# A two-sequence transformer block: the second sequence's first norm moved beside the first one's attention heads

**Trace summary.** The page is one execution under the profiler, slowest core; times in us unless marked ns, Lnnn a source line. Parts: engine busy times, 40 slices in busy tenths (PEclk is TensorE's granted clock), DMA queues, the critical chain, the costliest instruction groups (busy, mean ns, idle before and its releaser), DMA issues.

```text
span 2992.2 us, 56314 instructions; the slowest of 8 cores (2915.2 to 2992.2 us)
## 1 busy us (share of the span) xinstructions
PE 2791.5 (93%) x17892; PEld 1578.7 (53%) x17892; DVE 1513.3 (51%) x3496; ACT 1025.8 (34%) x2081; POOL 215.2 (7%) x641
## 2 busy tenths in 40 slices
PE   3699999999998989898759999999999989999999
PEld 2466666666664444443226666666666644444443
DVE  3355666666667534233212556666666665443111
ACT  3354544444444311102110554444444443211000
POOL 0011111111001000000000111100110100000000
PEclk9899999999999999999879999999999999999999
DMA  9853444443215686779992222321221157877453
GB/s 221 182 82 64 80 65 72 64 59 54 38 24 154 153 206 175 191 179 217 199 151 46 40 42 38 54 38 26 47 34 35 29 149 149 210 175 210 130 130 119
DMA packets 286971, 324.19 MB, mean 108 GB/s; under 512 B 212448, under 2 KB 212576, under 8 KB 274400
## 3 DMA queue, kind: packets, MB, share of 16 engines
q1 hardware_dynamic: 246816, 184.71, 29.6%
q0 software_dynamic: 16832, 68.76, 14.4%
q10 hardware_dynamic: 23040, 67.12, 6.9%
HBM read 271.83 MB, written 83.89 MB: 119 GB/s over the span
## 4 chain that ended last, share of the span: by engine, by line
PE 80%; DMA 10%; SPq 4%; DVE 3%; issue 2%; ACT 1%; DVEq 0%; POOL 0%; ACTq 0%; POOLq 0%
PE pp L883 28%; PE pp L879 14%; PE pp L806 12%; PE pp L824 9%; PE pz L922 7%; PE ps L935 6%; SPq L398 2%; DMA zTt<-xm0t 2%; DMA dx0t<-x2d 1%; SPq L289 1%; DMA xnTt<-xn3t 1%; PE pz L847 1%; PE pp L832 1%; PE pp L827 1%; DMA cx2t<-x2d 1%
## 5 line engine op out<-in xcount | busy, mean ns | idle before, releaser
L879 PE MATMUL pp<-wvt,xnTt 128*128 128x256 bf16 x4096 | 521.7, 277 | 76.3 <-DMA xnTt<-xn0t 37.2
L824 PE MATMUL pp<-wft,zTt 128*128 128x512 bf16 x2048 | 473.7, 385 | 63.3 <-DVE dx0t L615 52.3
L883 PE MATMUL pp<-xnTt,wqt 128*128 128x512 bf16 x2048 | 518.7, 380 | 5.3 <-DMA wqt<-wq 5.3
L883 PE MATMUL pp<-xnTt,wkt 128*128 128x512 bf16 x2048 | 516.4, 379 | 0.0
L879 PEld LDWEIGHTS pp<-wvt,xnTt 128*128 128x128 bf16 x4096 | 403.8, 99 | 152.6 <-issue 81.2
L806 PE MATMUL pp<-wot,zTt 128*128 128x512 bf16 x2048 | 462.2, 381 | 12.6 <-DMA zTt<-zr1tt 6.5
L824 PEld LDWEIGHTS pp<-wft,zTt 128*128 128x128 bf16 x2048 | 202.1, 99 | 299.0 <-issue 79.5
L806 PEld LDWEIGHTS pp<-wot,zTt 128*128 128x128 bf16 x2048 | 198.6, 98 | 240.9 <-issue 20.2
L883 PEld LDWEIGHTS pp<-xnTt,wqt 128*128 128x128 bf16 x2048 | 199.5, 98 | 187.7 <-issue 7.7
L883 PEld LDWEIGHTS pp<-xnTt,wkt 128*128 128x128 bf16 x2048 | 198.5, 98 | 183.8 <-issue 0.2
L763 DVE TENSOR_SCALAR sp1t<-ps 128x512 f32<-128x512 f32 (+3 forms) x384 | 220.8, 575 | 116.0 <-PE ps L935 98.2
(11 more groups left out here) (159 smaller groups left out, 2867.4 us busy)
## 6 DMA issues: line engine op xcount, KB each, us to landing
wvt<-wv POOLq DMA_DIRECT2D x16, 1024.0 KB, 9.2
wqt<-wq POOLq DMA_DIRECT2D x32, 512.0 KB, 5.6
wkt<-wk POOLq DMA_DIRECT2D x32, 512.0 KB, 7.2
wot<-wobd SPq DMA_DIRECT2D x8, 2048.0 KB, 7.9
x2d<-x2r0t ACTq DMA_DIRECT2D x16, 1024.0 KB, 6.4
x2d<-x2r1t ACTq DMA_DIRECT2D x16, 1024.0 KB, 7.7
wft<-wfbd SPq DMA_DIRECT2D x8, 2048.0 KB, 10.6
wobd<-wo POOLq DMA_DIRECT2D x16, 512.0 KB, 7.7
```

Source lines behind the costliest of these rows:

```text
L824: e.matmul(pp[:, :], B["zT"][:, z:z + 128], B["wf"][:, og * 8192 + dc * 512:og * 8192 + (dc + 1) * 512], start=(dc == 0), stop=False)
L879: r = e.matmul(pp[:, 0:256], B["xnT"][:, o:o + 128], B["wv"][:, dc * 256:(dc + 1) * 256], start=(dc == 0), stop=(dc == NDC - 1))
L883: r = e.matmul(pp[:, :], B["w" + kind][:, dc * DH:(dc + 1) * DH], B["xnT"][:, o:o + 512], start=(dc == 0), stop=(dc == NDC - 1))
```

**Old kernel.**

| what | value |
|---|---|
| three timed runs, median | 2983.19 us (2956.05 to 2998.52) |
| the profiled execution's own time | 2993.71 us |
| its span (slowest core, core 5) | 2992.2 us |
| spans of all cores | 2915.2 to 2992.2 us |
| second slowest core (core 6) | 2949.1 us |
| TensorE busy, core 5 | 2791.5 us (93%) |
| VectorE / ScalarE / GpSimd busy, core 5 | 1513.3 / 1025.8 / 215.2 us |
| mean granted TensorE clock, cores | 0.975 to 0.986 |

**Task.**

```python
x = x + attn(layernorm(x), Wq, Wk, Wv, Wo)        # x: (16, 2048, 2048) f32, 16 heads of 128
x = x + ffn(layernorm(x), W, b, lora_A, lora_B, gate_w, gate_b)
# attn: scores = clip(q k^T / sqrt(128), -1024, 1024) + ALiBi + causal mask; softmax; z v; @ Wo^T
# ffn:  x @ W^T + b + the gated top-2 of 8 rank-16 LoRA updates
```

**Modification.** The first sequence's norm at the start is transposed on TensorE into the score banks, and VectorE and ScalarE copy the transposes out. The second sequence's first norm is spread over the first eight heads of the first sequence, one of 16 row tiles every 15 score spans: load, statistics, scale, DMA transpose, and a store to a DRAM tensor xr, from which four quarters are loaded into xnT during stage C. The Wo and W quarters go on GpSimd's queue, in four pieces each. Stage C has eight residual chunk buffers in place of four. The removed functions are next_norm_out and wait_first; the waits of wo and wf count four pieces.

```diff
-ST_AT = {64 + 18 + _j * 43 // 16: _j for _j in range(NT)}
-XL_AT = {17 + _j * 43 // 16: _j for _j in range(NT)}
-TA_AT = {22 + _j * 43 // 16: _j for _j in range(NT)}
...
+NX_LOAD = {15 * _j: _j for _j in range(NT)}
+NX_STAT = {15 * _j + 6 + _k: (_j, _k) for _j in range(NT) for _k in range(4)}
+NX_RSTD = {15 * _j + 11: _j for _j in range(NT)}
+NX_NORM = {15 * _j + 12 + _k: (_j, _k) for _j in range(NT) for _k in range(4)}
+NX_TURN = {15 * _j + 17: _j for _j in range(NT)}
+NX_SAVE = {15 * _j + 22: _j for _j in range(NT)}
...
-            [(f"xq{i}", D, F32) for i in range(2)] + [(f"dx{i}", 512, F32) for i in range(4)]
-            + [(f"nb{i}", D, BF16) for i in range(2)]))
+            [("Zp0", 4096, BF16), ("xq0", D, F32), ("Zp1", 4096, BF16), ("xq1", D, F32),
+             ("Zp2", 4096, BF16), ("na0", D, BF16), ("na1", D, BF16),
+             ("Zp3", 4096, BF16), ("nt0", D, BF16), ("nt1", D, BF16)],
+            [("Zc", NDC * 512, BF16)] + [(f"dx{i}", 512, F32) for i in range(8)]))
...
+        B["ptp"] = [t.bitcast(BF16) for t in B["ps"]]
...
-    for i in range(4):
+    for i in range(NT):
+        if i >= 4:
+            e.wait_ge(S["ap"], i - 3)
         load_x(i)
-    for i in range(NT):
-        e.wait_ge(S["ap"], i + 1)
-        e.dma_start(transposed_out(B["xnT"], i), B[f"xn{i % 4}"][:, :],
-                    transpose=True).then_inc(S[f"xt{i % 4}"], 16)
-        if i + 4 < NT:
-            load_x(i + 4)
...
-        for h in range(NH - 2):
-            for g in range(4):
+        for t in range(NSP + LAG):
+            if t in Z_DONE:
...
                 z_transpose(s, h, g)
-        if s == 0:
-            e.wait_ge(S["wob"], 256)
-        z_transpose(s, NH - 2, 0)
-        load_wo(s, 0)
-        z_transpose(s, NH - 2, 1)
...
+            if s == 0 and t in NX_LOAD:
+                j = NX_LOAD[t]
+                e.wait_ge(S["ap"], 16 if j < 2 else 16 + j - 1)
+                e.dma_start(B[f"xq{j % 2}"][:, :], D_["x"].ap()[1][j]).then_inc(S[f"xq{j % 2}"], 16)
+            if s == 0 and t in NX_TURN:
+                j = NX_TURN[t]
+                e.wait_ge(S["ap"], 16 + j + 1)
+                if j >= 2:
+                    e.wait_ge(S[f"xs{j % 2}"], 16 * (j // 2))
+                e.dma_start(B[f"nt{j % 2}"][:, :].rearrange("p (c t) -> p c t", t=128),
+                            B[f"na{j % 2}"][:, :], transpose=True).then_inc(S[f"xt{j % 2}"], 16)
+            if s == 0 and t in NX_SAVE:
+                j = NX_SAVE[t]
+                e.wait_ge(S[f"xt{j % 2}"], 16 * (j // 2 + 1))
+                e.dma_start(D_["xr"].ap()[j // 4].rearrange("p (c t) -> p c t", t=512)
+                            [:, :, j % 4 * 128:(j % 4 + 1) * 128],
+                            B[f"nt{j % 2}"][:, :].rearrange("p (c t) -> p c t", t=128)
+                            ).then_inc(S[f"xs{j % 2}"], 16)
+            if t == SPAN0[NH - 1]:
+                for b in range(4):
+                    load_residual(s, b)
+            if t in B_DONE:
+                load_residual(s, B_DONE[t] + 4)
         for b in range(12, NB):
...
-            if b == 16 or b == 24:
-                q = (b - 16) // 8
-                if s == 0 and q == 0:
-                    e.wait_ge(S["wfb"], 256)
-                e.wait_ge(S["av_mm"], NSP * (s + 1))
-                e.dma_start(B["wf"][:, q * 8192:(q + 1) * 8192],
-                            D_["wfb"].ap()[q]).then_inc(S[f"wfl{q}"], 16)
...
-            if c >= 4:
-                e.wait_ge(S[f"os{c % 4}"], 16 * (16 * s + c // 4))
+            if c >= 8:
+                e.wait_ge(S[f"os{c % 8}"], 16 * (8 * s + c // 8))
             e.wait_ge(S[f"x2s{i % 2}"], 16 * (8 * s + i // 2 + 1))
             e.dma_start(c_chunk(B, c), D_["x2"].ap()[s][i][:, og * 512:(og + 1) * 512]
-                        ).then_inc(S[f"cc{c % 4}"], 16)
+                        ).then_inc(S[f"cc{c % 8}"], 16)
...
-                for b in range(2):
-                    e.wait_ge(S[f"x2s{b}"], 16 * (8 * s + 8))
-                e.dma_start(B["wf"][:, 2 * 8192:3 * 8192], D_["wfb"].ap()[2]).then_inc(S["wfl2"], 16)
-            if c == 7:
-                for b in range(2):
-                    e.wait_ge(S[f"mt{b}"], 16 * (8 * s + 8))
-                e.wait_ge(S["pp_ev"], unit_b(s, NB))
-                e.dma_start(B["wf"][:, 3 * 8192:4 * 8192], D_["wfb"].ap()[3]).then_inc(S["wfl3"], 16)
...
-                e.dma_start(B[f"xq{j % 2}"][:, :], D_["x"].ap()[1][j]).then_inc(S[f"xl{j % 2}"], 16)
-            if s == 0 and c in TA_AT:
...
-                e.wait_ge(S["ap"], 32 + j + 1)
...
-                e.dma_start(transposed_out(B["xnT"], j), next_norm_out(B, j)[:, :],
-                            transpose=True).then_inc(S[f"xt{j % 2}"], 16)
...
+    if early:
+        e.wait_ge(S["xl2"], 16)
...
+def load_quarter(e, out, src, q, sem):
+
+    for k in range(4):
+        e.dma_start(out[:, q * 8192 + k * 2048:q * 8192 + (k + 1) * 2048],
+                    src.ap()[q][:, k * 2048:(k + 1) * 2048]).then_inc(sem, 16)
...
+            e.wait_ge(S["wfb"], 256)
+        for k in range(8):
+            e.wait_ge(S["pp_mm"], unit_b(s, 12 + 5 * k))
+            e.dma_start(B["wf"][:, k * 2048:(k + 1) * 2048],
+                        D_["wfb"].ap()[k // 4][:, k % 4 * 2048:(k % 4 + 1) * 2048]
+                        ).then_inc(S[f"wfl{k // 4}"], 16)
...
+        load_quarter(e, B["wf"], D_["wfb"], 2, S["wfl2"])
...
+        load_quarter(e, B["wf"], D_["wfb"], 3, S["wfl3"])
...
+            for q in range(3):
+                e.wait_ge(S["pp_mm"], unit_c(0, 14 + 10 * q))
+                load_quarter(e, B["xnT"], D_["xr"], q, S[f"xr{q}"])
...
+            load_quarter(e, B["xnT"], D_["xr"], 3, S["xr3"])
...
+                if kind == "k" and x == NH - 1:
+                    if s == 0 and y == 0:
...
+                    e.wait_ge(S["pp_mm"], done + GROUP0[h] + n + 1)
+                    load_quarter(e, B["wo"], D_["wob"], y, S[f"wol{y}"])
+
...
                  bias=mv[:, 5:6]).then_inc(S["ap"], 1)
+
+
+def next_norm(e, sp, B, S):
+
+    if sp in NX_RSTD:
+        norm_scale(e, ln_first(1, NX_RSTD[sp]), B, S)
+    if sp in NX_NORM:
+        j, k = NX_NORM[sp]
+        n = ln_first(1, j)
+        mv = B["mv"][n % 2]
+        if k == 0:
+            e.wait_ge(S["nmr"], n + 1)
+            if j < 2:
+                e.wait_ge(S["tp_mm"], 4 * NT)
+            else:
+                e.wait_ge(S[f"xt{j % 2}"], 16 * (j // 2))
+        x = e.activation(B[f"na{j % 2}"][:, k * 512:(k + 1) * 512], B[f"xq{j % 2}"][:, k * 512:(k + 1) * 512],
+                         AF.Identity, scale=mv[:, 3:4], bias=mv[:, 5:6])
+        if k == 3:
+            x.then_inc(S["ap"], 1)
...
-    for i in range(NT):
-        if i >= 4:
-            e.wait_ge(S[f"xt{i % 4}"], 16 * (i // 4))
-        norm(e, i, B[f"xb{i % 4}"], B[f"xn{i % 4}"], B, S)
+    for i in range(NT + 2):
+        if i < NT:
+            if i >= 4:
+                e.wait_ge(S["tp_mm"], 4 * (i - 3))
+            norm(e, ln_first(0, i), B[f"xb{i % 4}"], B[f"xn{i % 4}"], B, S)
+        if i >= 2:
+            for g in (1, 3):
+                e.wait_ge(S["tp_mm"], 4 * (i - 2) + g + 1)
+                e.activation(transposed_out(B["xnT"], i - 2, 4 * g, 4), B["ptp"][1][:, 0:512],
+                             AF.Copy).then_inc(S["tpa"], 1)
...
+            if s == 0:
+                next_norm(e, sp, B, S)
...
-                elif j == 12:
-                    e.wait_ge(S["pp_mm"], unit_c(0, 32))
-                elif j >= 2 and j != 13:
-                    e.wait_ge(S[f"xt{j % 2}"], 64 + 16 * (j // 2))
-                norm(e, 32 + j, B[f"xq{j % 2}"], next_norm_out(B, j), B, S)
...
+        for g in (0, 2) if i < NT else ():
+            e.wait_ge(S["tp_mm"], 4 * i + g + 1)
+            e.tensor_copy(transposed_out(B["xnT"], i, 4 * g, 4),
+                          B["ptp"][0][:, 0:512]).then_inc(S["tpv"], 1)
...
-            if s == 0 and 64 + c in ST_AT:
-                j = ST_AT[64 + c]
-                e.wait_ge(S[f"xl{j % 2}"], 64 + 16 * (j // 2 + 1))
-                for k in range(4):
-                    chunk_stats(e, 32 + j, k, B[f"xq{j % 2}"][:, k * 512:(k + 1) * 512], B, S)
...
+        if s == 0 and t in NX_STAT:
+            j, n = NX_STAT[t]
+            if n == 0:
+                e.wait_ge(S[f"xq{j % 2}"], 16 * (j // 2 + 1))
+            chunk_stats(e, ln_first(1, j), n, B[f"xq{j % 2}"][:, n * 512:(n + 1) * 512], B, S)
...
+            if h < 0 and kind == "v" and s == 0:
+                e.wait_ge(S["tpv"], 2 * y + 2)
+                e.wait_ge(S["tpa"], 2 * y + 2)
+            if h < 0 and kind == "v" and s and y % 4 == 0:
+                e.wait_ge(S[f"xr{y // 4}"], 64)
...
+    for i in range(NT + 1):
+        for g in range(4 if i < NT else 0):
+            if g == 0:
+                e.wait_ge(S["ap"], i + 1)
+            if 4 * i + g >= 2:
+                e.wait_ge(S[("tpv", "tpa")[g % 2]], 2 * i + g // 2)
+            for j in range(4 * g, 4 * g + 4):
```

(165 more changed lines are left out.)

6 lines of the change are left out of this document (removed), and 2 rows, old and new, of the table NAMES.

**Predicted.** TensorE was taken to set the time wherever fed, with DMA holding it back at the start and in the first stage C. From 2983 us, minus 92 (32, 55, 5), plus 5: 2896, rounded to 2895; range 2855 to 2935.

**After the run.** Slower: a run takes 2.3% more time than it did.

The changed kernel takes 3050.27 us (median of four runs) against 2973.82 us of the kernel before (four runs). One run of the changed kernel, at 3490.96 us, fell into a slow state, with a granted clock of 0.81 on the cores of one die against 0.97, and is not in the ratio. The ratio is 1.0233, 95% interval 1.0126 to 1.034: longer beyond the noise, where faster was forecast, though the interval leaves open whether by more than 2%.

What follows compares the result with a forecast made beforehand.

Steps and rivals of the forecast that it cites:

- faster was forecast: Whole kernel: faster by over 2% was given a chance of 0.80, within 2% 0.17, slower 0.03.
- the transposes on TensorE fit in its idle time: Start of sequence 1: the norm's transposes, moved from DMA to TensorE, would fit where TensorE idles.
- the loads alone set the first step: Start: only loads remain, 16 MB and the weights, so some 100 to 115 us to the first step's end.
- DMA was read as the bound: Start, before the change: DMA engines 91% busy, 16 loads and 16 transposes taking turns on one queue.
- the gain of 32 us: Start: 32 us taken off the time by removing the DMA transposes there.
- 5 us of small waits forecast: First eight heads: some 64 statistics and 64 scale pieces on VectorE and ScalarE cost 5 us of new waits.
- the strongest way to lose: Late row loads stall VectorE, 3 to 5 us for each of 16 tiles; with 60 us lost, 2955 us.
- that stage C gains: First sequence's stage C: a queue with only residual chunks, twice as deep, saves 55 us on the slowest core.
- the cores drew together: First sequence's stage C: core 5 loses nearly all its 65 idle us, other cores 15 to 30, so differences shrink.
- The 55 us forecast for the slowest core: First sequence's stage C: 55 us taken off the slowest core's 2983 us.
- 15 to 30 had been forecast: First sequence's stage C: idle us that the cores other than core 5 should lose.
- 5 had been forecast for the turn from B to C: Turn from stage B to C: 5 us gained with the weight pieces on another queue.

**Why the prediction was wrong.**

**The main cause: a ring of program orders at the start.** The kernel got slower because its first step, up to the first score matmul, went from 139 to 208 us, and it did so because 16 tiles run through one serial chain of 11.2 us each (18 where q and k are projected too). The chain is a ring: its last step, the projection, lets its first begin for the next tile. VectorE does the statistics of the tile two ahead before it copies a tile's transposes out, ScalarE does that later tile's norm before its copies, and TensorE, in order too, has the next transposes behind the last project. So the buffers are four deep, but the steps of a turn follow one another. With the copies moved ahead in the orders of VectorE and ScalarE, and no instruction added or left out, the first step took 145 us and the kernel 2977.15 us, ratio to the kernel before 1.0003 (0.9961 to 1.0045). With the old DMA transposes put back at the start and all else changed, it took 142 us and 2982.43 us, ratio 1.0017 (0.9974 to 1.006). Either way the slowdown is gone, since what the rest of the change gains and loses nearly cancels.

**The step that failed: that the transposes on TensorE fit in its idle time, so that the loads alone set the first step, 100 to 115 us, 32 less than before.** It was 69 us longer, 101 away from the forecast, the largest of the misses. The transposes' own time did fit: all 256 took 30.7 us of TensorE in the changed kernel. What was counted was busy time, engine by engine; what was not followed is who waits for whom once the transposes' way out goes over two engines that have other work earlier in their order. DMA was read as the bound from its 91% before, and it fell to 44% of the first 150 us with the step 69 us longer, which shows that it was not what stood in the way any more. Even with the ring open the step was 145 us, so the gain of 32 us was wrong in its size too: TensorE still stood 24.3 us for ScalarE's copies, 12.3 for VectorE's and 17.1 for the first tile, and DMA was at 76% in the first 75 us and 35% in the second; the last of the 16 loads had landed 45 us before the end of the step. What sets these 145 us no run took apart.

**The clock took part, as a follower.** In the ring TensorE's mean granted clock was 0.67 between 75 and 150 us, a mix of its two levels, 1.2 and 2.4 GHz, and the 16 v matmuls of a tile took 3.0 to 3.6 us for 13 of the 16 tiles; with the ring open the clock was 0.85 and for nine tiles they took 1.9 us. The Trainium skill, "TensorE: Matmul & The Clock Gate", Part 1, says that the default state is throttled and that activity releases it; the trace agrees in its direction. Over the first step TensorE was busy for 104 of 208 us in the ring and for 90 of 145 with it open, on the same instructions: of the 63 us between the two, 13 are longer matmuls and 50 are standing.

**The head loop: 5 us of small waits forecast, 44 measured.** This is the second step that failed. Into the first sequence's head loop (scores, softmax and AV) the second sequence's norm had been moved. The forecast counted new small waits for its work on VectorE and ScalarE, and named as the strongest way to lose a row load that lands after its statistics are due, at 3 to 5 us for each of 16 tiles. That way was taken, in another form: VectorE stood for late rows two to five times a core, up to 25.6 us at once, 16 to 40 us in all and 27 in the mean. The price left out what stands ahead of a row load in SyncE's queue: a DMA transpose that landed after up to 47.9 us in company with weights, and a store that waits for it. With the row loads issued 14 score matmuls earlier the head loop fell from 907 to 890 us and VectorE's waits for rows were gone, but the heads' own transposes then stood behind the same issues (one took 32 us). With plain copies in place of the next norm's 16 transposes it fell to 885 us. With the stores of the transposed tiles in runs of 4 KB in place of 256 bytes it was 904 us, within the 900 to 909 that runs with an unchanged head loop took. So the transposes among the weights, and the queue that holds everything behind them, explain at least half. Six cores of the two runs with earlier row loads, on which VectorE and ScalarE waited for no DMA, took 871 to 881 us, 876 in the mean, against 863 before. Taken as an estimate for all cores, about 31 of the 44 us go with DMAs that come late, and about 13 are left for the statistics and scale pieces and whatever else; these 13 no run took apart.

**Right: that stage C gains, though not by how much.** The queue of residual chunks without the next norm's transposes, and twice as many buffers: the stage fell from 308 to 271 us in the mean, and the cores drew together there (268 to 274 us). Which of the edits gave how much was not separated. The 55 us forecast for the slowest core came from one execution, in which core 5 stood 52.3 us for a single chunk; that core gained 75 us (348 to 274), the other seven 24 to 43, where 15 to 30 had been forecast. In their spans the cores did not draw together: they lie 40 us apart, and their head loops 44. The two stages B fell by 4 and 6 us, where 5 had been forecast for the turn from B to C with the weight pieces on another queue; no run shows whether that queue is the reason. The 47 us of these three stages were paid with 113 at the start and in the head loop. With both repairs, the exchanged orders and the earlier row loads, the kernel took 2954.93 us, 0.9936 of the kernel before (0.99 to 0.9972): the gain in stage C was real, the cost lay in where its work went.

**What to carry to other kernels.**

When a transfer is replaced by work on compute engines, draw one turn of the loop through every engine's program order and add the lengths around it; buffers four deep help nothing if an engine does the next tile's work before it releases this one's. A stage whose DMA share falls while it gets longer has a new chain, and the spacing of the same instruction from tile to tile (here 11.1, 11.2, 11.2 us) shows it at once. Price a load in an in-order queue by what stands ahead of it there, and look whether moving work off a full stage puts it beside the weights of another.

**What had not been expected of the hardware.**

A DMA transpose of one 128 x 2048 bf16 tile from SBUF to SBUF landed after a median of 10.5 us and up to 47.9 in the head loop, a plain copy of the same tile after 7.2 and up to 19.1. While one was in flight, weights landed after as much as 41.5 us (in the kernel before 6.0 in the median and 14.3 at most), and its issue alone held SyncE's queue for up to 17.7 us in the changed kernel and 32 with the row loads issued earlier. The Trainium skill, "Advanced Engine Details and Errata", section "X-Bar Transpose (TRN2)", has transposing DMAs as fast as regular ones; beside other traffic this case's traces do not agree.
